# A fused cross-attention layer on one core: rounding and subtracting the context blocks on ScalarE and VectorE instead of GpSimd

### What does this kernel compute?

```python
def _L0_xattn_ref(q, k, v, w_q, b_q, w_k, b_k, w_v, b_v, w_o, b_o):   # D_MODEL, N_HEAD = 512, 16
    qh = _split_heads(q @ w_q.T + b_q)
    kh = _split_heads(k @ w_k.T + b_k)
    vh = _split_heads(v @ w_v.T + b_v)
    d_k = qh.shape[-1]
    scores = jnp.einsum('bhqd,bhkd->bhqk', qh, kh) / jnp.sqrt(jnp.float32(d_k))
    attn = jax.nn.softmax(scores, axis=-1)
    out = jnp.einsum('bhqk,bhkd->bhqd', attn, vh)
    B, H, S, d = out.shape
    out = out.transpose(0, 2, 1, 3).reshape(B, S, H * d)
    return out @ w_o.T + b_o
...
x = x + _L0_xattn_ref(_layernorm(x, axis=-1), ctx_1024, ctx_1024, ...)
x = x + _L0_attn_ref(_layernorm(x, axis=-1), ...)
x = x + _L0_ffn_ref(_layernorm(x, axis=-1), ...)
```

### What was edited?

The first two context blocks are still split by GpSimd, now in eight instructions of one contraction tile each. From the third block on, ScalarE rounds and VectorE subtracts: after each group of four score slots, behind the key half of that group, each engine handles one contraction tile of the block after next. ScalarE's first such instruction in a block waits for that block's load. The one semaphore of the split becomes two, counted per contraction tile.

```diff
@@ -245,7 +245,8 @@
 
 
         ctx_loaded = [sem("ctx_loaded0"), sem("ctx_loaded1")]
-        split_done, acc_zeroed, ones_row_set = sem("split_done"), sem("acc_zeroed"), sem("ones_row_set")
+        ctx_hi_done, ctx_lo_done = sem("ctx_hi_done"), sem("ctx_lo_done")
+        acc_zeroed, ones_row_set = sem("acc_zeroed"), sem("ones_row_set")
         k_made, kh_done, kl_done, v_made, v_done = (sem("k_made"), sem("kh_done"), sem("kl_done"), sem("v_made"),
                                                     sem("v_done"))
         stacked = [sem(f"stacked{two}") for two in range(G // 2)]
...
@@ -378,13 +379,13 @@
 
                 def move_block(b, first, last, load):
                     if load:
-                        sp.wait_ge(split_done, 2 * r.count(b) + 2)
+                        sp.wait_ge(ctx_lo_done, CT * (r.count(b) + 1))
                         sp.dma_start(staging[:, b[1]], ctx_rows(after(b, 2))).then_inc(ctx_loaded[b[1]], 16)
                     if not last:
                         for two in range(G // 2):
                             stack_keys(r, after(b), two)
                 over_blocks(sp, move_block)
-                sp.wait_ge(split_done, 2 * (r.past + NB))
+                sp.wait_ge(ctx_lo_done, CT * (r.past + NB))
                 sp.dma_start(wo_sb, wo_d.rearrange("(c p) n -> p c n", p=P)).then_inc(tail_loaded["wo"], 16)
 
             move(first_run)
...
@@ -450,18 +451,13 @@
             def split(r, b):
 
                 pool.wait_ge(ctx_loaded[b[1]], 16 * (b[0] + r.past_loads[b[1]] + 1))
-                round_to(c_sb[:, b[1], 0], staging[:, b[1]]).then_inc(split_done, 1)
-                pool.wait_ge(split_done, 2 * r.count(b) + 1)
-                pool.tensor_tensor(c_sb[:, b[1], 1], staging[:, b[1]], c_sb[:, b[1], 0].bitcast(F32),
-                                   ALU.subtract).then_inc(split_done, 1)
-
-            def split_blocks(r):
-                def split_block(b, first, last, load):
-                    if load:
-                        pool.wait_ge(k_made, G * (r.count(b) + 1))
-                        pool.wait_ge(v_made, KT * (r.count(b) + 1))
-                        split(r, after(b, 2))
-                over_blocks(pool, split_block)
+                for c in range(CT):
+                    pool.tensor_tensor(c_sb[:, b[1], 0, c], staging[:, b[1], c], ones[:, 0:1].to_broadcast([P, BLK]),
+                                       ALU.mult).then_inc(ctx_hi_done, 1)
+                for c in range(CT):
+                    pool.wait_ge(ctx_hi_done, CT * r.count(b) + c + 1)
+                    pool.tensor_tensor(c_sb[:, b[1], 1, c], staging[:, b[1], c], c_sb[:, b[1], 0, c].bitcast(F32),
+                                       ALU.subtract).then_inc(ctx_lo_done, 1)
 
             pool.wait_ge(ones_set, 1)
             split(first_run, (0, 0))
...
@@ -476,7 +472,6 @@
             pool.memset(acc, 0.0).then_inc(acc_zeroed, 1)
             pool.wait_ge(sampled, G)
             split(first_run, (0, 1))
-            split_blocks(first_run)
 
             with general_path(pool):
                 pool.wait_ge(tail_loaded["wup"], 16)
...
@@ -496,7 +491,6 @@
                 pool.wait_ge(ones_row_set, 2)
                 split(again, (0, 0))
                 split(again, (0, 1))
-                split_blocks(again)
 
 
             def lo_part(name, lo, w, hi, n=1):
...
@@ -616,7 +610,7 @@
 
             def begin(r):
 
-                pe.wait_ge(split_done, 2 * r.past + 2)
+                pe.wait_ge(ctx_lo_done, CT * (r.past + 1))
                 for kind, n in STEPS:
                     if kind == "S" and r is first_run:
                         sample_scores(n)
...
@@ -664,7 +658,7 @@
                         for s in steps[:2]:
                             scores(r, b, s, first)
                         if g == 0:
-                            pe.wait_ge(split_done, 2 * r.count(nxt) + 2)
+                            pe.wait_ge(ctx_lo_done, CT * (r.count(nxt) + 1))
                         pe.wait_ge(v_done, KT * r.count(nxt) + g)
                         project(r, nxt, "V", g, 6)
                         for s in steps[2:]:
...
@@ -923,11 +917,23 @@
                 act.wait_ge(q_stacked, 16 * STACK_DMAS)
 
             def attend(r):
+                def context_hi(b, c, first):
+
+                    if c == 0:
+                        act.wait_ge(ctx_loaded[b[1]], 16 * (after(b, 2)[0] + r.past_loads[b[1]] + 1))
+                        act.wait_ge(k_made, G * (r.count(b) + 1))
+                        act.wait_ge(v_made, KT * (r.count(b) + 1))
+                        if first:
+                            act.wait_ge(ctx_lo_done, CT * (r.past + 2))
+                    act.activation(c_sb[:, b[1], 0, c], staging[:, b[1], c], ACT.Copy).then_inc(ctx_hi_done, 1)
+
                 def exp_block(b, first, last, load):
                     for s in range(SLOTS):
                         exps(r, b, s, first)
                         if s % KT == KT - 1 and not last:
                             key_hi(r, after(b), s // KT, False, 7)
+                        if s % KT == KT - 1 and load:
+                            context_hi(b, s // KT, first)
                 over_blocks(act, exp_block)
 
             begin(first_run)
...
@@ -1129,6 +1135,12 @@
             def attend(r):
                 v.wait_ge(acc_zeroed, r.before + 1)
 
+                def context_lo(b, c):
+
+                    v.wait_ge(ctx_hi_done, CT * (r.count(b) + 2) + c + 1)
+                    v.tensor_tensor(c_sb[:, b[1], 1, c], staging[:, b[1], c], c_sb[:, b[1], 0, c].bitcast(F32),
+                                    ALU.subtract).then_inc(ctx_lo_done, 1)
+
                 def sum_block(b, first, last, load):
                     for s in range(SLOTS):
                         sum_exps(r, b, s, first)
...
@@ -1136,6 +1148,8 @@
                             value(r, after(b), s // KT, None if first else b, 6)
                         if s % KT == KT - 1 and not last:
                             key_lo(r, after(b), s // KT, 7)
+                        if s % KT == KT - 1 and load:
+                            context_lo(b, s // KT)
                 over_blocks(v, sum_block)
 
             def finish(r):
```

### Where does the old version spend its time?

One profiled execution on the slowest core, in us unless ns is written; L12 is line 12 of the kernel. 1 busy time (PEld: TensorE's weight loads), 2 busy tenths in 40 slices (PEclk: granted clock), 3 DMA queues, 4 the chain that ended last, 5 costly groups with the idle time before them and its releaser, 6 DMA issues.

```text
span 2178.3 us, 39872 instructions
## 1 busy us (share of the span) xinstructions
PE 2044.9 (94%) x15011; PEld 1575.2 (72%) x15011; DVE 1703.8 (78%) x1360; ACT 977.1 (45%) x1078; POOL 583.2 (27%) x129
## 2 busy tenths in 40 slices
PE   6999999999999999999999999999999999993977
PEld 5777777777777777777777777777777777762965
DVE  5778787787878878778787787877878778777676
ACT  2444444444444444444444444444444444452440
POOL 5331131311313113132131321312213122103761
PEclk8999999999999999999999999999999999995978
DMA  5434434444344443444434444344443444444220
GB/s 168 112 105 106 125 91 111 106 106 125 89 111 109 106 125 85 111 112 106 125 82 111 115 106 117 88 111 118 106 116 87 111 121 105 108 155 156 78 77 10
DMA packets 111651, 234.72 MB, mean 108 GB/s; under 512 B 20065, under 2 KB 21761, under 8 KB 104321
## 3 DMA queue, kind: packets, MB, share of 16 engines
q1 hardware_dynamic: 111618, 234.29, 41.1%
HBM read 77.95 MB, written 0.54 MB: 36 GB/s over the span
## 4 chain that ended last, share of the span: by engine, by line
PE 67%; DVE 17%; issue 12%; ACT 3%; DMA 1%; DVEq 0%; SPq 0%; ACTq 0%
PE ps L573 19%; PE ps L570 17%; PE ps L612 13%; PE ps L600 13%; DVE arena L1110 10%; ACT arena L905 2%; DVE k_split L1095 2%; PE ps L788 1%; PE ps L844 1%; DVE arena_r L1267 1%; PE ps L766 1%; DVE ctx_split L1089 1%; PE ps L876 1%; DMA arena<-in_wq 1%; DVE route L1315 0%
## 5 line engine op out<-in xcount | busy, mean ns | idle before, releaser
L1110 DVE TENSOR_TENSOR arena<-arena 128x1024 f32<-128x1024 f32 x784 | 1270.4, 1620 | 348.6 <-ACT arena L905 303.6
L905 ACT ACTIVATE arena<-ps 128x1024 f32<-128x1024 f32 x784 | 761.4, 1024 | 695.3 <-PE ps L600 590.5
L573 PE MATMUL ps<-ctx_split,w_split 128*128 128x512 f32 x2352 | 578.3, 395 | 40.1 <-DVE k_split L1095 40.1
L447 POOL TENSOR_TENSOR ctx_split<-staging,ones 128x2048 fp32r<-128x2048 f32 x49 | 199.8, 4077 | 1386.3 <-DMA staging<-in_ctx 1336.6
L570 PE MATMUL ps<-w_split,ctx_split 128*128 128x512 f32 x2352 | 570.3, 391 | 0.0
L573 PEld LDWEIGHTS ps<-ctx_split,w_split 128*128 128x128 f32 x2352 | 429.9, 189 | 132.5 <-DVE k_split L1095 49.4
L570 PEld LDWEIGHTS ps<-w_split,ctx_split 128*128 128x128 f32 x2352 | 428.6, 188 | 81.2
L600 PEld LDWEIGHTS ps<-q_stack,k_stack 97*128 97x128 f32 x3136 | 412.7, 190 | 99.1 <-issue 80.3
L600 PE MATMUL ps<-q_stack,k_stack 97*128 97x256 f32 x3136 | 458.9, 289 | 1.5 <-ACT arena L905 0.8
L612 PE MATMUL ps<-arena 128*32 128x256 f32 x6272 | 379.9, 382 | 0.0
L612 PEld LDWEIGHTS ps<-arena 128*32 128x32 f32 x6272 | 183.3, 109 | 169.5 <-issue 67.8
(11 more groups left out here) (201 smaller groups left out, 601.8 us busy)
## 6 DMA issues: line engine op xcount, KB each, us to landing
k_stack<-k_split SPq DMA_DIRECT2D x1176, 128.0 KB, 2.4
staging<-in_ctx SPq DMA_DIRECT2D x49, 1024.0 KB, 4.8
wup<-in_wup SPq DMA_DIRECT2D x1, 4096.0 KB, 16.1
wgate<-in_wgate SPq DMA_DIRECT2D x1, 4096.0 KB, 13.8
wdown<-in_wdown SPq DMA_DIRECT2D x1, 4096.0 KB, 24.1
wup<-in_wproj SPq DMA_DIRECT2D x2, 2048.0 KB, 10.4
wgate<-in_wproj SPq DMA_DIRECT2D x1, 2048.0 KB, 8.2
oproj<-in_oproj SPq DMA_DIRECT2D x1, 2048.0 KB, 13.4
```

Source lines behind the costliest of these rows:

```text
L447: return pool.tensor_tensor(dst, src, ones[:, 0:1].rearrange("p (o n) -> p o n", o=1).to_broadcast([P, CT, BLK]), ALU.mult)
L573: mm = pe.matmul(ps[:, bank, :], w_sb[:, w, c, n * P:(n + 1) * P], c_sb[:, b[1], s, c, :], start=(i == 0), stop=(i == len(terms) - 1))
L905: act.activation(probs[:, s % 4], ps[:, 2 * (s % 2):2 * (s % 2) + 2, :], ACT.Exp, scale=SCALE).then_inc(exp_done, 1)
L1110: v.tensor_tensor(acc[:, HG * g:HG * (g + 1), :], acc[:, HG * g:HG * (g + 1), :], probs[:, s % 4], ALU.add).then_inc(summed, 1)
```

### How long did it take before?

| | |
|---|---|
| median of 3 runs | 2182.72 us (2180.98 to 2183.13) |
| span of the profiled execution | 2178.3 us |
| TensorE (PE) busy | 2044.9 us, 94% |
| VectorE (DVE) busy | 1703.8 us, 78% |
| ScalarE (ACT) busy | 977.1 us, 45% |
| GpSimd (POOL) busy | 583.2 us, 27% |
| L1110, sums of exponentials, x784 | 1270.4 us, 1620 ns each |
| L905, exponentials, x784 | 761.4 us, 1024 ns each |
| L447, GpSimd rounds, x49 | 199.8 us, 4077 ns each |
| L455, GpSimd subtracts, x49 | 267.8 us, 5466 ns each |
| `staging` loads, x49 | 1024 KB each, 4.8 us to landing |

### What happened to the run time?

The kernel now needs 1.7% more time.

The changed kernel takes 2218.3 us (median of 4 runs, 2216.05 to 2219.89) against 2181.85 us for the kernel before (4 runs, 2180.05 to 2183.13): ratio 1.0166, 95% interval 1.0154 to 1.0179. It is slower by 36.5 us, or 0.78 us for each of the 47 blocks whose split moved.

A forecast was written before the change was run, and what follows sets the result against it. TensorE was taken to set the pace, four quarters of 9.46 us per block. A wait of +1.95 us less a gain of 1.13 us, +0.82 us times 47 blocks, gave +38.5 us: 2221 us, range 2200 to 2245 us.

The forecast's parts named there:

- forecast of a slower kernel: Whole kernel: the change makes it slower, 2221 us; chance of slower 0.79, of faster 0.15, of within 0.2% 0.06.
- TensorE sets the pace: Loop over context blocks: TensorE is busy for all of an undisturbed quarter of 9.46 us, and a block needs four.
- GpSimd out of the loop: One quarter in four lasts 10.59 instead of 9.46 us; without GpSimd in the loop this 1.13 us per block goes.
- the stretched sums: In one quarter in four, two of VectorE's sums stretch to 8.94 us beside GpSimd's passes over the context.
- the late keys: In the same quarter the keys come late because of VectorE's stretched sums; the quarter lasts 10.59 us.
- The moved work: Four 128x512 tiles per block for ScalarE and VectorE, about 0.7 us each, fit into their idle time and cost nothing.
- The wait costs 1.95 us per block: ScalarE's first rounding waits for the context load ahead of the exponentials, so TensorE finishes two score slots 1.95 us late.
- The way in which the change could have come out faster: Load issued or landing some 4 us earlier against the block: no wait, 53 us gained, 2130 us; chance of faster 0.15.
- the sum left out: The forecast's sum: +1.95 - 1.13 = +0.82 us per block, times 47 blocks with a load, +38.5 us.

### Why the forecast of a slower kernel held, and where its terms were off

The main cause: ScalarE takes its instructions in program order, and its first rounding in each block stands in front of the exponentials while the load that it reads is still under way; TensorE needs those exponentials. The trace of the changed kernel shows ScalarE idle for 181.9 us in 42 such waits between 200 and 1900 us, and TensorE behind it. With each load issued ahead of the twelve small key transfers that it had stood behind in SyncE's program, and all else as it was, the kernel took 2127.96 us instead of 2218.3: the late landing cost 90.3 us, 1.92 us for each of 47 blocks. The change also brought a gain: the same kernel is 53 us faster than the one before the change, 1.13 us per block. Slower by 36.5 us is the difference between the two.

Waits of the changed kernel between 200 and 1900 us (engine and line waited for: us in total, times, longest):

```profile
ACT ctx_split L928 <- DMA staging<-in_ctx: 181.9, 42, 4.8
DVE ctx_split L1141 <- ACT ctx_split L928: 176.8, 42, 4.7
PEld ps L594 <- ACT arena L899: 77.1, 86, 1.9
...
PE ps L594 <- ACT arena L899: 50.2, 86, 1.4
```

Point by point:

TensorE sets the pace, with four quarters of 9.46 us per block: this held. With the load early, successive loads are issued 37.84 us apart, four times 9.46, and TensorE is busy throughout.

GpSimd out of the loop gives 1.13 us per block: this held in size, 53 us over 47 blocks. The loss before the change sat in one place, the key projection that waits once per block for VectorE's half of the keys. TensorE's waits for it in the kernel before, 200 to 1900 us:

```profile
PEld ps L573 <- DVE k_split L1095: 47.2, 44, 1.3
PE ps L573 <- DVE k_split L1095: 38.3, 44, 1.1
```

Together with the 0.16 us by which such a projection ordinarily overlaps the slots before it in the trace, and with its own 3.05 us instead of 2.91, the idle piece of 0.87 us on average makes 1.17 us per block, 55 us over 47 blocks: as much as the whole gain. None of these waits is left with the early load. The chain of waits of the kernel before shows how they came about (start us, us, what; "issue" is time in which the engine waited for nothing that the profile shows), and below it stand GpSimd's second pass and an addition of VectorE beside the first:

```profile
1014.25 3.40 DVE arena L1110
...
1017.85 5.26 issue
1023.12 0.75 DVE k_split L1095
1023.87 0.04 issue
1023.91 1.21 PE ps L573 x4
```

```profile
1013.02 0.69 DVE L1102 TENSOR_TENSOR arena<-ps,rows 128x512 f32<-128x512 f32 x1
...
1016.64 5.46 POOL L455 TENSOR_TENSOR ctx_split<-staging,ctx_split 128x2048 fp32r<-128x2048 f32 x1
```

GpSimd's passes ran from 1012.47 to 1016.56 and from 1016.64 to 1022.10 us. The first of the two sums ended at 1017.65 us, 1.09 us after the first pass, and the second at 1023.19 us, 1.09 us after the second pass; an undisturbed sum takes 1.23 us. So each sum got nearly all of its work done only when a pass had ended. The addition of the value bias, which reads one of its inputs from PSUM, took its usual 0.69 us in the middle of the first pass. By the Trainium skill, "SBUF — State Buffer", under "SBUF: two separate sides", a VectorE instruction with two inputs in SBUF and a GpSimd instruction that reads SBUF exclude one another: whichever starts first has the shared ports for its whole instruction, and the other blocks. The trace agrees: in this kernel and in the three where passes of GpSimd were added, no sum that started during a pass ended less than 1.08 us after it.

The forecast named both the stretched sums and the late keys. They are not one thing, and I took them for one when I first added passes of GpSimd to the kernel that rounds and subtracts its context tiles behind the later groups (2128.35 us without passes) and expected 2165 us or more: with 8.1 us of passes that stretched two sums to 7.63 us, the kernel took 2128.07 us and lost nothing, since the key half still came 0.88 us early. With 11.0 us of passes, started where the old split had started, it took 2161.09 us and lost 33 us: 29 us by a context tile that came late for a value projection, and only some 4 us at the key projection. What is lost is what passes the deadline of the next reader.

The moved work, about 0.7 us per tile, costs nothing in itself: this held. It took 0.62 us on ScalarE and 0.68 us on VectorE, and it cost nothing where the load had landed. Behind a late landing the first rounding is on TensorE's path, and the forecast had it there, inside the wait: with all four tiles shrunk to one column and the waits kept, the kernel took 2192.17 us, 26 us less. Some 18 us of that are the shorter rounding (0.20 instead of 0.62 us), and most of the rest is, by estimate, the clock, of which more below.

The wait costs 1.95 us per block: the total came out at 1.92 us, but in part by luck. I read the landing off one block in which it took 5.53 us from issue to GpSimd's start, and took off only 0.05 us; in the next block of the same trace it was 4.85 us, and the median landing on the page was 4.8 us. What the wait cost can be read from the time between the issues of two successive loads, which is one block. There are 45 such times after the first; 37 of them were 39.3 to 40.1 us in the changed kernel, 39.55 on average, against 37.84 with the early load: the wait proper, rounding included, is 1.71 us, and my term was 0.24 us too large. It alternates, with loads issued 1.8 and 1.3 us ahead of the second group: TensorE's first idle piece was 0.56 to 0.97 us in one block and 1.16 to 1.44 us in the next.

The way in which the change could have come out faster, that the load would be issued or land some 4 us earlier once it no longer waited for GpSimd, did not open: in the blocks read above the load was issued 1.78 us ahead of the second group before the change (1006.94 to 1008.72 us) and after it (1029.12 to 1030.90 us).

What the sum left out is TensorE's clock. In the other 8 blocks the granted clock averaged 0.96 and the time from load to load was 40.4 to 41.1 us, 40.9 on average and so 1.35 us more; 8 x 1.35 is 11 us, or 0.23 us per block. It fills the gap that the first error left, so that the sum came out right by two errors of one size. Two stretches, ahead of such a dip and in it (us, busy PE, PEld, DVE, ACT, POOL, granted clock, DMA share, GB/s), then TensorE at that place:

```profile
990.00:995.00 5.00, 3.70 (x20) 2.86 (x19) 0.99 (x2) 1.88 (x3) 0.00 (x0) 1.00 0.40 170
996.20:1000.70 4.50, 4.50 (x18) 3.31 (x20) 4.01 (x4) 1.24 (x2) 0.00 (x0) 0.62 0.00 0
```

```profile
994.72 0.73 PE L594 MATMUL ps<-q_stack,k_stack 97*128 97x256 f32 x4 [1.30 <-ACT arena L899]
995.64 0.74 PE L594 MATMUL ps<-q_stack,k_stack 97*128 97x256 f32 x4 [0.19 <-ACT arena L899]
...
996.22 4.50 PE L567 MATMUL ps<-ctx_split,w_split 128*128 128x512 f32 x12
```

TensorE had been busy for 3.70 of 5.00 us and idle for 1.30 us in one piece; then twelve products that take 2.91 us at full clock took 4.50 us, at a granted clock of 0.62, between its levels of 1.2 and 2.4 GHz. Such dips came in 8 blocks of the loop: in one near its start, after an idle piece of 2.14 us (at 117 us), and in 7 of the 22 later blocks of the kind with the longer idle piece; what picks these 7, the runs do not settle. With the work shrunk to one column, one dip was left; with the load early, none.

Had the moved work itself been the cause, the two kernels that kept it and lost the wait would have stayed at 2218 us. With the load issued early the kernel took 2127.96 us, and with the load at its place in SyncE's program but no context tile worked on before the second group's end, 2128.35 us. What stays open: a loss by GpSimd was rebuilt only in part (33 of 53 us), with passes of other lengths than the old split, with VectorE's added tiles beside them, and mostly at another late reader, so the full 53 us is tied to GpSimd by the waits of the trace and by its absence, not by putting the old split back alone.

### What carries over to other kernels?

Before work that reads a transfer is handed to an engine with a deadline, look up when that transfer lands against the place in the engine's program: an engine that only served the transfer could wait at no cost, and ScalarE could not. If it lands too late, issue it earlier, or place the work one group later; here either turned 1.7% slower into 2.5% faster than the kernel before. And an overlap of GpSimd with VectorE is judged by the next reader's deadline, not by how much the sums stretch.

### What did the runs show of the hardware?

- VectorE's sums with two SBUF inputs ran one by one in the gaps between GpSimd's instructions: of two sums issued together beside two passes, each ended 1.08 to 1.09 us after a pass did. So in these kernels the cut of GpSimd's work into instructions set when VectorE got through. VectorE's additions with one input in PSUM took 0.68 us beside a pass as elsewhere.
- The hold-up went the other way too: GpSimd's multiplication of 128x2048 took 3.60 us with no sum under way at its start, 3.81 us where it started 0.34 us before a running sum ended, and 4.09 us where it started 0.63 us before.
- After idle pieces of TensorE of 1.17 to 1.39 us in an otherwise full loop, the next key projection took 4.4 to 4.5 us instead of 2.9 in 7 blocks (granted clock 0.62 over 4.5 us in the one at 996 us), which cost about as much again as the idle piece itself. In 15 other blocks it took 2.9 us after pieces of 1.16 to 1.44 us, and after pieces of 0.56 to 0.97 us it always did.
